# Linear attention's weight loading merged into its main block, and three token tiles, not two, summed by the experts

### What does this kernel compute?

```python
x = x + L0_attn(layernorm(x))               # gated chunks
x = x + L0_xattn(layernorm(x), ctx)
x = x + L0_ffn(layernorm(x))                # 16 routed experts, 8 per token, and a shared one
x = x + L1_attn(layernorm(x))               # causal linear attention, 16 heads of 16
x = x + L1_xattn(layernorm(x), ctx)
x = x + L1_ffn(layernorm(x))
# L0_ffn: a token's output is the sum of 8 weighted expert rows and the shared expert's row
# L1_attn: q, k from Wqk, v from Wv; per head (q k^T, masked to j <= i) v, over a learned normaliser; then Wo, bo
```

### What does the change do?

`FIRST` goes from 2 to 3 in both stages. The experts gather and sum tiles 0, 1 and 2; the third tile's rows land in the buffer of the raw expert weights, once the last of these are split. `EARLY`, the number of groups that linear attention sums before chunk 0, falls from 4 to 2. `linear_weights` and its block are gone: its loads, splits, gathers and the mask's fill stand at the head of each engine's part of the main block, and the raw weights are loaded into the second half of `la_qm`, which chunk 1's queries fill later. GpSimd issues two groups, fills the mask, and goes on with the rest of the gathers.

```diff
-    EARLY, FIRST = 4, 2
+    EARLY, FIRST = 4, 3
...
                 for i in range(FIRST):
+                    if i == 2:
+                        pool.wait_ge(s_wdh, NS + 1)
+                        pool.wait_ge(s_wdl, NS + 1)
                     for k in range(KSEL):
-                        nc.gpsimd.indirect_dma_start(back[i % 2][:, k * D:(k + 1) * D], None, results[:, :],
-                                                     bass.IndirectOffsetOnAxis(ap=slots[:, i, k:k + 1], axis=0)).then_inc(s_back[i % 2], 16)
+                        nc.gpsimd.indirect_dma_start(back[i][:, k // 4, k % 4 * D:(k % 4 + 1) * D], None, results[:, :],
+                                                     bass.IndirectOffsetOnAxis(ap=slots[:, i, k:k + 1], axis=0)).then_inc(s_back[i], 16)
...
                 add_back(0)
                 take(NU - 1)
                 add_back(1)
+                add_back(2)
...
-        GH, FIRST = 4, 2
+        GH, FIRST = 4, 3
         EARLY = 2 * (TPC - FIRST)
...
+        spare = qm[:, 1].rearrange("p k h n -> p (k h n)")
+        rqk, rkv = (spare[:, n * 2 * KD * D:(n + 1) * 2 * KD * D].rearrange("p (k n) -> p k n", k=KD) for n in range(2))
...
+            @block.sync
+            def _(sp):
+                for arrived, (raw, source, _, _) in zip(w_in, weights):
+                    sp.dma_start(raw, source).then_inc(arrived, 16)
+                for place, source in loads:
+                    sp.dma_start(place, source).then_inc(in_, 16)
+                sp.wait_ge(in_, 16 * len(loads))
...
-                for part in range(8):
+                prepare(0, 0, 0)
+                pe.wait_ge(w_low, len(weights))
+                for part in range(1, 8):
                     prepare(part, 0, 0)
+                pe.wait_ge(in_, 16 * len(loads))
...
+                for n, (raw, _, high, _) in enumerate(weights):
+                    a.wait_ge(w_in[n], 16)
+                    nc.scalar.activation(high, raw, ACT.Copy).then_inc(w_high, 1)
+                a.wait_ge(in_, 16 * len(loads))
                 root(0)
...
+                for m in range(EARLY):
+                    gather(pool, m)
+                nc.gpsimd.memset(tri[:], 1.0).then_inc(s_made, 1)
+                pool.wait_ge(s_made, 1)
                 nc.gpsimd.affine_select(out=tri[:], in_=tri[:], compare_op=ALU.is_ge, fill=0.0, base=0,
                                         pattern=[[1, P]], channel_multiplier=-1).then_inc(s_made, 1)
-                pool.wait_ge(s_made, 1)
-
-                for m in range(EARLY + 3, EARLY + 2 * TPC):
+                pool.wait_ge(s_made, 2)
+
+                for m in range(EARLY, EARLY + 2 * TPC):
                     gather(pool, m)
+                pool.wait_ge(in_, 16 * len(loads))
...
+                for n, (raw, _, high, low) in enumerate(weights):
+                    v.wait_ge(w_high, n + 1)
+                    nc.vector.tensor_tensor(low, raw, high.bitcast(F32), ALU.subtract).then_inc(w_low, 1)
+                for m in range(EARLY):
+                    collect(v, m)
                 variance(0)
                 normalise(0)
-                v.wait_ge(s_made, 1)
+                v.wait_ge(in_, 16 * len(loads))
+                v.wait_ge(s_made, 2)
                 for part in range(8):
                     prepare(part, 0, 0)
                     collect(v, EARLY + part)
```

More of the change, by code:

```diff
@@ L70, in __init__ @@
         self.rstd_ln = self.sb("rstd_ln", [P, NT])
-        self.slots = self.sb("slots", [P, NT - 2, 8], mybir.dt.uint32)
+        self.slots = self.sb("slots", [P, NT - 3, 8], mybir.dt.uint32)
     def sb(self, name, shape, dt=F32, ctx=None):
@@ L359, in experts @@
         s_summed_stats = core.sem("mx_summed_stats")
-        s_sent, s_back = (s_sent, core.sem("mx_sent_odd")), (s_back, core.sem("mx_back_odd"))
+        s_sent, s_back = (s_sent, core.sem("mx_sent_odd")), (s_back, core.sem("mx_back_1"), core.sem("mx_back_2"))
         F16 = mybir.dt.float16
@@ L371, in chunk_of @@
             return t if t < EARLY else t - NS if t >= EARLY + NS else (t - EARLY) % 2
-        back = (xg[:].rearrange("p s q n -> p (s q n)")[:, 0:KSEL * D], ys[:].rearrange("p s n -> p (s n)"))
+        back = (xg[:].rearrange("p s q n -> p (s q n)")[:, 0:KSEL * D].rearrange("p (k n) -> p k n", k=2),
+                ys[:].rearrange("p s n -> p (s n)").rearrange("p (k n) -> p k n", k=2), raw[:].rearrange("p s a k n -> p (s a k n)")[:, 0:KSEL * D].rearrange("p (k n) -> p k n", k=2))
         def span(i):
@@ L747, in add_back @@
                 def add_back(i):
[L749 to L754, removed]
+                    v.wait_ge(s_back[i], 16 * KSEL)
+                    four = back[i][:, 0]
+                    nc.vector.tensor_tensor(four, four, back[i][:, 1], ALU.add).then_inc(s_added, 1)
+                    v.wait_ge(s_added, 3 * i + 1)
+                    nc.vector.tensor_tensor(four[:, 0:2 * D], four[:, 0:2 * D], four[:, 2 * D:4 * D], ALU.add).then_inc(s_added, 1)
+                    v.wait_ge(s_added, 3 * i + 2)
+                    nc.vector.tensor_tensor(four[:, 0:D], four[:, 0:D], four[:, D:2 * D], ALU.add).then_inc(s_added, 1)
+                    v.wait_ge(s_added, 3 * i + 3)
+                    nc.vector.tensor_tensor(x[:, i, :], x[:, i, :], four[:, 0:D], ALU.add).then_inc(s_summed, 1)
                     v.wait_ge(s_summed, i + 1)
@@ L2028, in _ @@
                 v.wait_ge(s_counted, NT)
[L2031 to L2066, removed]
 def linear_attention(core, w):
@@ L2113, in collect @@
                 nc.vector.bn_stats(core.stats[:, t, :], x[:, t, :]).then_inc(s_rowed, 1)
[L2115 to L2122, removed]
         HB = P // DH
@@ L2125, in linear_attention @@
         qm = core.sb("la_qm", [P, 2, KD, HB, CH], ctx=ctx)
+        spare = qm[:, 1].rearrange("p k h n -> p (k h n)")
+        rqk, rkv = (spare[:, n * 2 * KD * D:(n + 1) * 2 * KD * D].rearrange("p (k n) -> p k n", k=KD) for n in range(2))
+        rn_ = spare[:, 4 * KD * D:4 * KD * D + KD * NH].rearrange("p (k n) -> p k n", k=KD)
+        weights = [(rqk, w["Wqk"], wqk[0][:], wqk[1][:]), (rkv, w["Wkv"], wkv[0][:], wkv[1][:]), (rn_, w["Wn"], wn[0][:], wn[1][:])]
+        loads = [(bq, w["bq"]), (bk, w["bk"]), (bkv[:], w["bkv"].partition_broadcast(P)), (bn, w["bn"]), (wo[:], w["Wo"]),
+                 (bo[:], w["bo"].partition_broadcast(P))]
+        w_in = [core.sem(f"la_stage_w{n}_in") for n in range(len(weights))]
+        w_high, w_low, in_ = (core.sem(f"la_stage_{q}") for q in ("whigh", "wlow", "in"))
         kT = core.sb("la_kT", [P, 2, KD, CH], ctx=ctx)
@@ L2312, in _ @@
                 a.wait_ge(s_nbn, 1)
-                a.wait_ge(s_made, 1)
+                a.wait_ge(s_made, 2)
                 for part in range(8):
@@ L2316, in _ @@
                 root(1)
+                a.wait_ge(w_low, len(weights))
                 pipeline(a, NT, TPS, [(0, 0), (2, "out"), (0, "root"), (0, 1)], step, per=TPC, ahead=True)
```

### Where does the old version spend its time?

How to read it: one execution, slowest core, us unless ns; L and a number is a source line. 1 busy time by engine, 2 the same in 40 slices (tenths; PEclk the granted TensorE clock), 3 DMA queues, 4 the chain that set the end, 5 groups by cost and what they waited for, 6 DMA issues and landing times. The chain is left out here.

```text
span 2546.0 us, 35571 instructions
## 1 busy us (share of the span) xinstructions
PE 2177.7 (86%) x12578; PEld 1852.8 (73%) x12578; DVE 1769.6 (70%) x3316; ACT 939.9 (37%) x1397; POOL 790.6 (31%) x765
## 2 busy tenths in 40 slices
PE   4977667984899999999999973899999689996888
PEld 3754446872478888888888862788888478885777
DVE  6768726766848888888888853777774556665776
ACT  2222122222335555555555522343332144443332
POOL 1011101221024444444444336776650010002321
PEclk9978788996589999999999996999999689997999
DMA  2000020002026666666666632332210000001001
GB/s 87 1 1 0 25 77 11 0 6 86 25 63 202 202 204 206 203 203 203 204 206 207 196 100 83 96 90 81 84 56 1 27 6 1 0 1 38 9 26 34
DMA packets 124796, 213.12 MB, mean 84 GB/s; under 512 B 26964, under 2 KB 83542, under 8 KB 123806
## 3 DMA queue, kind: packets, MB, share of 16 engines
q1 hardware_dynamic: 96527, 133.33, 15.7%
q0 software_dynamic: 28112, 77.77, 11.0%
HBM read 157.28 MB, written 50.89 MB: 82 GB/s over the span
## 5 line engine op out<-in xcount | busy, mean ns | idle before, releaser
L438 POOL DMA_INDIRECT moe_xg<-moe_rows,moe_token x316 | 344.2, 1089 | 391.4 <-DVE moe_wsel L732 289.1
L94 PE MATMUL moe_gu<-moe_xh,moe_wh 128*128 128x512 f32 x696 | 283.0, 407 | 2.4 <-issue 2.4
L95 PE MATMUL moe_gu<-moe_xl,moe_wh 128*128 128x512 f32 x696 | 274.8, 395 | 0.0
L96 PE MATMUL moe_gu<-moe_xh,moe_wl 128*128 128x512 f32 x696 | 274.8, 395 | 0.0
L2097 POOL DMA_INDIRECT la_back<-moe_results,slots x240 | 234.9, 979 | 121.2 <-issue 63.6
L548 ACT ACTIVATE moe_h<-moe_gu 128x512 f32<-128x512 f32 x174 | 104.0, 598 | 358.8 <-PE moe_gu L96 358.0
L706 DVE TENSOR_TENSOR moe_h<-moe_h,moe_gu 128x512 f32<-128x512 f32 x174 | 119.6, 687 | 141.2 <-ACT moe_h L548 140.9
L94 PE MATMUL moe_y<-moe_wh,moe_hh 128*128 128x256 f32 x696 | 194.4, 279 | 1.4 <-DVE x_rows L718 1.4
L95 PE MATMUL moe_y<-moe_wl,moe_hh 128*128 128x256 f32 x696 | 194.7, 280 | 0.0
L96 PE MATMUL moe_y<-moe_wh,moe_hl 128*128 128x256 f32 x696 | 194.1, 279 | 0.0
L96 PEld LDWEIGHTS moe_gu<-moe_xh,moe_wl 128*128 128x128 f32 x696 | 132.2, 190 | 30.0
(11 more groups left out here) (569 smaller groups left out, 5498.7 us busy)
## 6 DMA issues: line engine op xcount, KB each, us to landing
moe_raw<-moe_weights_dram SPq DMA_DIRECT2D x80, 512.0 KB, 3.7
moe_results<-moe_ys SPq DMA_DIRECT2D x79, 512.0 KB, 4.0
moe_raw<-moe_weights_dram SPq DMA_DIRECT2D x80, 256.0 KB, 3.4
moe_xg<-moe_rows,moe_token POOLq DMA_INDIRECT x316, 3.6
x_rows<-x_dram SPq DMA_DIRECT2D x8, 512.0 KB, 8.3
moe_rows<-moe_xn SPq DMA_DIRECT2D x8, 512.0 KB, 3.1
out_dram<-x_rows SPq DMA_DIRECT2D x16, 256.0 KB, 2.1
la_back<-moe_results,slots POOLq DMA_INDIRECT x240, 2.8
```

What stands on the lines that cost most here:

```text
L94: nc.tensor.matmul(out, lh, rh, start=start, stop=False, **kw)
L95: nc.tensor.matmul(out, lh, rl, start=False, stop=False, **kw)
L96: return nc.tensor.matmul(out, ll, rh, start=False, stop=stop, **kw)
L438: nc.gpsimd.indirect_dma_start(xg[:, n % 2, q, :], None, rows[:, :], bass.IndirectOffsetOnAxis(ap=token[:, q, n:n + 1], axis=0)).then_inc( ...
```

### How long did it take before?

| what | value |
|---|---|
| time, median of 3 | 2546.52 us |
| profiled execution, its own time | 2548.78 us |
| its span | 2546.0 us, mean granted TensorE clock 0.919 of full |
| TensorE, VectorE, ScalarE, GpSimd busy | 2177.7, 1769.6, 939.9, 790.6 us |
| `la_back` gathers (line 2097) | 240, 979 ns each, 2.8 us median from issue to landing |
| an add-back of one tile in the experts (lines 752 to 756) | 2.40 us for three additions, 0.43 for the last, 0.43 for its statistics; 3.3 us from first start to last end |

### Faster or slower?

Faster: a run takes 0.68% less time than it did.

The changed kernel takes 2526.4 us (median of 4, 2524.26 to 2529.84) against 2546.11 us, a ratio of 0.9932, 95% interval 0.9914 to 0.9949. Measured once more, unaltered and with more executions of the kernel before beside it, it takes 2531.69 us against 2545.49 us, ratio 0.9941 (0.9926 to 0.9956): 13.8 us less. (Ratios and intervals are those on record; the quotients of the medians differ from them by up to 0.0011.) Both times lie in the forecast range of 2526 to 2540 us, the first only 0.4 us above its lower end. The profiled execution took 2529.84 us, with a span of 2527.3 us at a mean granted clock of 0.922.

The account below looks back on a forecast made before the run. GpSimd's gathers were taken to set the pace where the change acts; after 7.5 us lost to the third tile, unbroken gathers still bring chunk 1's sums, and the end, 15.5 us earlier: 2531 us, range 2526 to 2540.

Parts of the forecast that it names:

- The total: Whole kernel: chunk 1's sums, and so the end, come 15.5 us earlier, giving 2531 us, 0.6% faster.
- The cost of the third tile: End of the experts: eight more gathers at 1.27 us apart move it from 1516.6 to 1524.1, 7.5 us lost.
- Gathers running on through chunk 0: Linear attention before the main loop: ten groups run without a break from 1527.1, chunk 1's sums at 1581.5, not 1597.
- The end of the last sums: Chunk 1 before the main loop: last gather's rows land at 1579.5, sums are done at 1581.5.
- Chunk 0's start: Linear attention's first chunk: transposes move from 1561.6 to about 1544.5, some 17 us earlier, and do not bind.
- The feared side: VectorE's key and value biases, in order with waiting sums, hold the loop; only 7.5 us lost remain, 2554 us.
- The main loop's rate: Linear attention's main loop: should keep its own rate, so the end moves by the same 15.5 us.

### Why was the prediction right, and which of its terms were off?

The main cause of the gain is that GpSimd's gathers no longer stand still. They fetch the experts' rows for linear attention's first two chunks of 512 tokens, chunk 0 and chunk 1, and are issued one after another every 1.25 us; VectorE must have summed the last group of chunk 1 before it can enter the main loop. In the kernel before, the boundary behind the weights' block (3.0 us) and the wait for VectorE to empty one of three full buffers (9.9 us) left GpSimd without a gather for 13.4 us; after the change 0.9 us are left. With the block merged alone, the stretch from the experts' first gather of summed rows to chunk 1's transposes fell from 112.2 to 100.0 us (the kernel took 2532.06 us, ratio 0.9939); with both parts of the change it is 98.0 us. With the two blocks kept and the first one issuing four groups of gathers rather than seven, which cuts the standstill by 8.4 us, it fell by 8.8 us; with 8.0 us of work put into GpSimd's queue in the changed kernel, it rose by 7.5 us.

- **The total.** 15.5 us were forecast, from 2546.5 to 2531 us. That stretch, up to the end of chunk 1's statistics, shrank by 14.3 us. The times fell by 19.7 us in the first measurement and by 13.8 us in the second. The kernel before, measured against itself, had times from 2540.8 to 2552.6 us, and its trace reached the stretch at 1488.9 us once and at 1482.8 us the other time. So some 14 us are the change's, and the excess of the first measurement is spread between executions; it brought that measurement within 0.4 us of the range's lower end.
- **The cost of the third tile.** Forecast 7.5 us; the experts' end came 8.9 us later, counted from their first gather (27.7 us before, 36.6 after). The third tile's gathers were taken to follow every 1.27 us, but its eight starts span 10.2 us (1503.9 to 1514.1), 1.45 us each: two of them took 1.67 and 1.62 us rather than 0.95, which is the 1.4 us that the forecast lacked. The way from there to the next stage's first gather was 0.9 us shorter than before (2.0 rather than 3.0 us), so that this gather came 8.0 us later, 0.4 us more than the forecast had (1519.5 to 1527.1).
- **Gathers running on through chunk 0.** That ten groups would be issued without a break held, but by a margin that the forecast did not weigh. The sixth group needs the buffer of the third, which VectorE emptied at 1547.05, while GpSimd was ready for it at 1548.90; in the kernel before, a gather that did wait for a buffer started 0.8 us after it was emptied (1567.54, then 1568.33). So chunk 0's first sums could have come about 1 us later before the gathers stood still again, an estimate from these rows. The size was nearly right: from the first gather of linear attention to the end of chunk 1's statistics the forecast was 54.4 us and the trace shows 55.6 (1522.24 to 1577.89). The 40 gathers and the mask took 50.9 us from first to last start rather than 49.5, with eight of these gathers longer than 1 us, up to 1.34. (The 49.5 take 1.25 us a gather; at the 1.27 us that the forecast used for the third tile they would have been 50.2.) These 1.2 us and the 0.4 us above, less 0.4 us by which chunk 1's statistics ended later in the kernel before (1597.4) than estimated (1597), are the step from 15.5 to 14.3 us.
- **The end of the last sums goes by landing, not by the gather's own duration.** The forecast took 2.8 us from a gather's start to its rows' arrival, and that held. The last gather starts at 1573.18 and is 0.95 us long; the addition that needs its rows starts at 1575.82. The Trainium skill, in Perfetto Trace Analysis, section DMA Instruction — SWDGE (GPSIMD), says that the profiler ends such an instruction when the last descriptor is written, not when the data has moved. The trace agrees, with 2.64 us against 0.95.
- **Chunk 0's start, off the path.** Forecast 17 us earlier, measured 15.3 (its transposes 57.4 us after the experts' first gather, before 72.7). Beside these 0.4 us, the term that was missed is ScalarE's table load. In the kernel before it ran from 1558.14 while VectorE computed the variance; now it starts when the variance is there, at 1537.84, and takes 1.28 us of chunk 0's chain. It cost nothing here: TensorE waited 12.16 us for chunk 1 afterwards, and the buffers, where the room is only the 1 us named above, were still emptied in time.
- **The feared side.** The forecast's strongest objection was that VectorE adds chunk 0's key and value biases in order with sums that wait for gathers, so that this chain would hold the loop where it was. It did not: VectorE made chunk 0's last bias addition and then still waited 2.59 us for chunk 1's last rows. Nor did chunk 0 set the gain: where the first block issued only its own four groups, chunk 0's transposes came 14 us earlier, the standstill shrank by 8.4 us, and the stretch by 8.8 us.
- **The main loop's rate.** From the end of chunk 1's statistics to the last tile's addition it took 398.9 us before and 399.9 after; it kept its rate within 0.3%, as the forecast assumed.
- **The third tile's worth.** With it alone the kernel took 2539.31 us, ratio 0.9988 (0.9969 to 1.0006), and the same stretch shrank by 2.5 us: 8 gathers of 1.25 us saved ahead of the loop, against a first gather that comes 7.9 us later. On top of the merge the third tile gave 2.0 us (100.0 to 98.0). The two traces of the kernel before differ by 0.6 us in this stretch. Work moved across the seam on the same engine returns little more than it takes.

### What carries over to other kernels?

Find the engine whose queue feeds the next stage, here GpSimd with its gathers, and look for stretches in which it issues nothing; a block boundary costs what it holds up there, and here it held up more when so much was issued ahead of it that every buffer was full behind it. If the boundary can't be merged away, issue only what this side of it needs: that alone gave 8.8 of the 14 us. When gathers are to run on through another chain, check by how much each buffer comes free in time. When two executions differ by some us, cut both traces at corresponding instructions and compare stretches, so that what varies elsewhere is not booked to the change.

### What did the runs show of the hardware?

- A gather on GpSimd mostly takes 0.95 us, but two of the third tile's took 1.67 and 1.62 us; both started while VectorE ran an addition of 128x1024 with both operands in the on-chip memory that holds the tiles. The changed kernel's timeline:

```profile
1503.92 1.67 POOL L457 DMA_INDIRECT moe_raw<-moe_results,moe_slots  x1 [0.30 <-issue]
...
1508.40 1.62 POOL L457 DMA_INDIRECT moe_raw<-moe_results,moe_slots  x1 [0.30 <-issue]
```

```profile
1503.55 1.22 DVE L755 TENSOR_TENSOR moe_xg<-moe_xg 128x1024 f32<-128x1024 f32 x1
...
1507.99 1.22 DVE L755 TENSOR_TENSOR moe_ys<-moe_ys 128x1024 f32<-128x1024 f32 x1
```

  Both ended 0.8 us after that addition did. So did ten others of the changed kernel, from 1490 to 1600 us, that started at least 0.1 us after a VectorE operation of such two operands (additions, subtractions, a product) with at least 0.18 us of it to go: 0.81 to 0.83 us from its end to theirs, whether its size was 128x1024, 128x512 or 128x256. The gather at 1505.90 had 0.06 us to go and took 0.95 us. One beside an addition as long, but with one operand among TensorE's results (`moe_y`), took 0.95 us too:

```profile
1506.85 1.22 DVE L722 TENSOR_TENSOR x_rows<-x_rows,moe_y 128x1024 f32<-128x1024 f32 x1
1507.15 0.95 POOL L457 DMA_INDIRECT moe_raw<-moe_results,moe_slots  x1 [0.30 <-issue]
```

  The Trainium skill, in GPSIMD Engine Reference, section Key points, says that GpSimd shares its interfaces to on-chip memory with VectorE, and that they contend when VectorE has two inputs there. The rows agree with it: such a gather seems to be held until the addition ends. No run took the additions away, so this is read from the times and not shown by an experiment.

- The kernel before's executions spread over 12 us in one measurement (2540.8 to 2552.6, twelve of them) and over 18 us in another (2533.6 to 2551.8, twenty), with granted clocks of 0.917 to 0.925. The stretch in question, measured twice in the kernel before, repeated within 0.6 us.
